# A cross-attention and mixture-of-experts kernel: the order of the projections, score steps and PSUM copies in the attention part

## The edit

TensorE's list takes the turns of the query's stack ahead of V's second tile, the first score step ahead of that tile's second half, a third V quarter behind score step 1, and the turns of the third key tile behind score step 4 (they stood ahead of value step 1). Value step 2 and score step 5 are written out in the list; the loop that follows starts at 3. ScalarE's list has the same copies, squares and exponentials in another order: the first weight block's high part (`split_hi(0)`) comes ahead of `copy_v(1)` and `exps(1)`. One copy, `evacuate(1, 1)`, goes from ScalarE to VectorE. VectorE makes the key weights' second low part ahead of `normed(0)`, sums the squares of the second key tile later, and normalizes the third keys ahead of splitting the second.

```diff
             key_weights_hi(1)
+            squares(1)
             value_weights_hi(0)
-            squares(1)
-            value_weights_hi(1)
             rsqrt_guess(1)
             squares(2)
+            value_weights_hi(1)
+            squares(3)
             evacuate(0, 0)
+            query_hi()
             evacuate(0, 1)
-            squares(3)
-            query_hi()
+            copy_v(0)
+            evacuate(1, 0)
             rsqrt_guess(2)
-            evacuate(1, 0)
-            evacuate(1, 1)
-            copy_v(0)
             exps(0)
+            split_hi(0)
             copy_v(1)
             exps(1)
+            exps(2)
             evacuate(2, 1)
-            split_hi(0)
-            exps(2)
             exps(3)
             copy_v(2)
+            exps(4)
             evacuate(3, 1)
-            for s in range(4, STEPS):
+            for s in range(5, STEPS):
...
             newton_steps(0)
+            key_weights_lo(1)
             normed(0)
             key_parts(0)
-            key_weights_lo(1)
+            sums(1)
             value_weights_lo(0)
-            sums(1)
-            sums(2)
             newton_steps(1)
             normed(1)
             value_weights_lo(1)
             query_lo()
+            sums(2)
             sums(3)
+            evacuate(1, 1)
             newton_steps(2)
             normed(2)
+            normed(3)
             key_parts(2)
-            normed(3)
             key_parts(3)
...
             project_v(1, range(KT // 2))
-            project_v(2, range(1))
             project_v(0, range(KT // 2, KT))
             stack_transposes(1)
-            project_v(1, range(KT // 2, KT))
+            project_v(2, range(1))
             pe.wait_ge(consts, CONSTS_V)
             scores(0)
+            project_v(1, range(KT // 2, KT))
             project_v(2, range(1, 2))
-            stack_transposes(2)
             scores(1)
+            project_v(2, range(2, 3))
             values(0)
             scores(2)
-            stack_transposes(3)
+            stack_transposes(2)
             values(1)
             scores(3)
-            project_v(2, range(2, KT))
+            project_v(2, range(3, KT))
             scores(4)
-            for s in range(2, STEPS):
+            stack_transposes(3)
+            values(2)
+            scores(5)
+            for s in range(3, STEPS):
```

## The computation

```python
# per core: x (100, 512), context (361, 512); 32 heads of 16; 16 experts, hidden 352, top 6
q = layernorm(x) @ Wq.T;  k = context @ Wk.T;  v = context @ Wv.T   # k, v interleaved in a reshape
q, k = rmsnorm(q), rmsnorm(k)                       # per head
attn = softmax(q @ k.T * 16 ** -0.5)
x = x + attn @ v
h = layernorm(x)
cw = top 6 of softmax(h @ gate_w.T)
x = x + sum over e of cw[:, e] * ((silu(h @ w_gate[e].T) * (h @ w_up[e].T)) @ w_down[e].T)
```

## Where the time went without the edit

| what | value |
|---|---|
| measured, median of 3 | 153.99 us |
| the profiled execution's own time | 153.84 us |
| its span on core 3, the slowest (cores 150.1 to 152.0) | 152.0 us |
| TensorE busy | 139.4 us (92%) |
| VectorE busy | 123.2 us (81%) |
| ScalarE busy | 99.0 us (65%) |
| largest groups of the chain that ended last | g_bank 20%, u_bank 20%, y_bank 18% of the span |
| granted TensorE clock, all cores | 0.998 to 1.000 of 2.4 GHz |

### Profiler output for the unedited kernel

One profiled execution on the slowest core, in us unless ns is written; L12 is line 12 of the kernel. 1 busy time (PEld: TensorE's weight loads), 2 busy tenths in 40 slices (PEclk: granted clock), 3 DMA queues, 4 the chain that ended last, 5 costly groups with the idle time before them and its releaser, 6 DMA issues.

```text
span 152.0 us, 2357 instructions; the slowest of 8 cores (150.1 to 152.0 us)
## 1 busy us (share of the span) xinstructions
PE 139.4 (92%) x917; PEld 96.6 (64%) x917; DVE 123.2 (81%) x160; ACT 99.0 (65%) x101; POOL 1.5 (1%) x16
## 2 busy tenths in 40 slices
PE   0989979977899799999999999999999999999992
PEld 0426367646567377777777777777777777777781
DVE  0454967897998889999999989898998989898341
ACT  3045068477999589994949679494959769480210
POOL 2000000000000100000000000000000000000000
PEclk9999999999999999999999999999999999999999
DMA  5999999999300999999999999999999999100001
GB/s 131 211 298 257 348 393 323 306 336 328 140 4 13 334 297 302 306 325 351 321 358 351 338 356 336 330 369 332 347 343 354 341 326 392 71 0 0 0 0 54
DMA packets 6277, 39.23 MB, mean 258 GB/s; under 512 B 692, under 2 KB 892, under 8 KB 2044
## 3 DMA queue, kind: packets, MB, share of 16 engines
q1 hardware_dynamic: 6268, 39.10, 77.0%
HBM read 38.90 MB, written 0.20 MB: 257 GB/s over the span
## 4 chain that ended last, share of the span: by engine, by line
PE 68%; DMA 10%; DVE 8%; ACT 5%; issue 4%; SPq 2%; ACTq 0%
PE g_bank L951 20%; PE u_bank L951 20%; PE y_bank L972 18%; DMA w_v<-in_w_qv 10%; PE at_bank L962 2%; PE acc_bank L860 2%; PE s_bank L841 1%; ACT probs L424 1%; ACT w_hi L382 1%; SPq L311 1%; PE lg_bank L1001 1%; DVE ms L550 1%; PE g_bank L1001 1%; DVE kn L575 1%; DVE wv_lo L636 1%
## 5 line engine op out<-in xcount | busy, mean ns | idle before, releaser
L540 DVE TENSOR_TENSOR w_lo<-raw,w_hi 128x2048 fp32r<-128x2048 f32 x33 | 74.5, 2283 | 0.1
L382 ACT ACTIVATE w_hi<-raw 128x2048 fp32r<-128x2048 f32 x31 | 57.3, 1913 | 0.0
L510 ACT ACTIVATE a_hi<-at_bank 128x400 fp32r<-128x400 f32 x11 | 5.6, 505 | 25.1 <-PE at_bank L962 25.1
L972 PE MATMUL y_bank<-w_hi,a_hi 128*100 128x512 f32 x40 | 15.8, 395 | 0.0
L972 PE MATMUL y_bank<-w_hi,a_lo 128*100 128x512 f32 x40 | 15.7, 393 | 0.0
L972 PE MATMUL y_bank<-w_lo,a_hi 128*100 128x512 f32 x40 | 15.7, 392 | 0.0
L951 PE MATMUL u_bank<-w_hi,h_hi 128*100 128x512 f32 x44 | 14.4, 408 | 0.0
L951 PE MATMUL g_bank<-w_hi,h_hi 128*100 128x512 f32 x44 | 13.9, 396 | 0.3 <-ACT h_hi L493 0.3
L951 PE MATMUL g_bank<-w_lo,h_hi 128*100 128x512 f32 x44 | 13.8, 394 | 0.0
L951 PE MATMUL g_bank<-w_hi,h_lo 128*100 128x512 f32 x44 | 13.7, 393 | 0.0
L951 PE MATMUL u_bank<-w_lo,h_hi 128*100 128x512 f32 x44 | 13.7, 392 | 0.0
(11 more groups left out here) (143 smaller groups left out, 188.3 us busy)
## 6 DMA issues: line engine op xcount, KB each, us to landing
raw<-in_w_moe SPq DMA_DIRECT2D x33, 1024.0 KB, 15.3
ck<-in_ck SPq DMA_DIRECT2D x4, 448.0 KB, 7.7
w_q<-in_w_qv SPq DMA_DIRECT2D x2, 512.0 KB, 11.8
w_v<-in_w_qv SPq DMA_DIRECT2D x2, 512.0 KB, 16.0
head_sb<-in_head SPq DMA_DIRECT2D x1, 352.0 KB, 3.3
out<-x SPq DMA_DIRECT2D x2, 100.0 KB
```

What stands on the lines that cost most here:

```text
L382: nc.scalar.activation(part(u, 0)[:, :, :], raw[raw_index(u)][:, :, :], ACT.Copy).then_inc(hi_made, 1)
L510: nc.scalar.activation(a_parts[j % 2][0][:, :, :].rearrange("p k t -> p (k t)"), at_bank[:, j % 2, 0:FT * N], ACT.Copy).then_inc(a_hi_made, 1)
L540: nc.vector.tensor_tensor(part(u, 1)[:, :, :], raw[raw_index(u)][:, :, :], part(u, 0)[:, :, :].bitcast(F32), ALU.subtract).then_inc(lo_mad ...
L972: last = nc.tensor.matmul(y_bank[0:N, :], a_parts[j % 2][a][:, f, :], part(u, b)[:, f, :], start=(j == 0 and f == 0 and n == 0), stop=(j = ...
```

## On the chip

Slower: a run takes 1.8% more time than it did.

The changed kernel takes 156.93 us (median of 6 runs, 156.26 to 157.3), against 153.94 us for the kernel before, run beside it (153.33 to 154.35). The ratio is 1.0184, with a 95% interval of 1.0157 to 1.0212: 3.0 us slower. It lies outside the forecast range of 152.8 to 154.5 us. The ratio leaves out executions in which one die as a whole ran longer than the other (two of the changed kernel, at 156.85 and 157.11 us).

What follows compares the result with a forecast made beforehand. The prediction took VectorE's splits ahead of `outputs(0)` to bound the experts' start, with TensorE gapless from 57 us. It summed 153.99 - 0.3 = 153.7 us and predicted 153.6 us, range 152.8 to 154.5.

Steps and rivals of the forecast that it cites:

- What limits the start of the experts: Before the experts: VectorE's splits end at about 46.9 to 47.1 us, and `outputs(0)` starts there instead of at 47.29.
- the 2.6 us: First step of the third key tile at about 39.7 instead of 42.31 us, so turned sums some 2.6 us earlier.
- The size and the sign of the rest: Gain reaching the end: at most 0.39 us unless the third turns come earlier; with their shift, 0.2 to 0.4 us.
- The step that failed: From `outputs` to the end: first expert product follows at the same distance, the end with it, 153.99 - 0.3 = 153.7 us.
- only 0.39 us of use for it: At `outputs(0)`: of 2.6 us won on TensorE and ScalarE, the most that reaches the end unless third turns come earlier.
- The forecast way to the slower side: Third turns slip over 1 us behind ScalarE's exponentials and copies; splits, outputs and end follow, to about 154.9 us.

## Afterwards

### Why the prediction was wrong

**The main cause.** The change made TensorE idle just before the experts, and the idle time took away half its clock in their first products. On core 3 the granted clock fell from 1.00 to 0.50 (from 2.4 to 1.2 GHz) at about 52.5 us, and the first two weight blocks with the product of the experts' gate took 9.62 us instead of 6.44. That loss of 3.2 us is more than the 0.82 us by which that core started the experts earlier. With TensorE's two waits filled by products that are thrown away, the changed kernel took 154.24 us instead of 156.93; and the kernel before without its own 8 filler products took 157.5 us instead of 153.96. The Trainium skill, "TensorE: Matmul & The Clock Gate", Part 1, describes a clock gate with two states, 1.2 and 2.4 GHz, the lower one following on too little activity. The trace agrees with that in its two levels, 1.00 and 0.50 of 2.4 GHz.

**What limits the start of the experts: right.** The prediction said that TensorE's turned attention sums would come some 2.6 us earlier and that VectorE's weight splits would swallow nearly all of it. The turned sums of core 3 began at 43.98 instead of 46.61 us, 2.63 us earlier, and VectorE's first reciprocal of the outputs at 46.48 instead of 47.29, right behind its splits. With the turns of the third key tile put ahead of a V quarter and a score step, the experts' transposes began 0.85 to 1.15 us earlier, on every core. That the 2.6 us came out so closely is luck in part: the first step of the third key tile began at 38.91 us, 3.4 us and not 2.6 earlier than before, and counted from the start of the query's projection the turned sums came 0.7 to 2.6 us earlier, depending on the core.

**The size and the sign of the rest: off.** The prediction counted 0.2 to 0.4 us won, from the timeline of core 3 alone, with the turns of the third key tile at 36.7 to 37.1 us. (Its sum ends at 153.7 us and its forecast says 153.6.) On that core they came at 36.38 and it gained 0.82 us, but it was one whose value weights had arrived late in the profiled execution of the kernel before (ScalarE waited 4.4 us for them). Seen from the start of the query's projection, `outputs(0)` began at 30.63 to 30.66 us on four cores of the kernel before and at 30.98 to 31.00 on all cores of the changed one: 0.3 us later, because the turns of the third key tile came 0.9 us later there (20.88 against 20.00). So nothing was won at the slowest core: with TensorE's waits filled, the changed kernel was at 1.0027 of the kernel before (1.0007 to 1.0047), and the cores at full clock had a median span of 151.6 us against 151.5.

**The step that failed.** "The first expert product follows `outputs` at the same distance, and the end with it." The product did start at the same distance (5.43 us behind `outputs(0)` on core 3, 5.44 before), but the end did not follow: the work behind it was taken to cost the same, and its first part cost 9.62 us instead of 6.44. The prediction's own sum held the warning: 2.6 us won on TensorE and only 0.39 us of use for it means over 2 us more of idle time on TensorE (the waits on core 3 grew by 1.94 us). It read that time as lost gain and not as a cost. The kernel before had 8 filler products in that place, and they no longer filled it: on core 3 they ran from 47.57 us, with 1.18 us idle ahead of them and 1.54 us behind, where before one wait of 0.78 us stood.

**The forecast way to the slower side was another one.** It named the turns of the third key tile slipping by more than 1 us, for 154.9 us. They were 0.9 us later on six of the eight cores, and `outputs(0)` on four of them came 0.3 us later for it. That is too little to explain a kernel 3.0 us slower.

**Why the median moved so far.** The time is that of the slowest of eight cores. In the changed kernel 29 of 48 readings (one core in one execution each) were below 0.995, but every execution had at least 3 such cores, so every execution paid. In the changed kernel with only the turns of the third key tile moved earlier, 15 of 88 readings were low, and 10 of 11 executions still had one. A fall that is rare on a core can be the rule for the chip.

### What to carry to other kernels

When time is won on an engine whose successor waits for another engine, write down where the idle time goes and what it does to TensorE's clock; filler products sized for the old wait have to be sized again. Rate a change by the engine that ends the wait last, here VectorE: the changed kernel with the turns of the third key tile moved earlier and 14 instead of 8 filler products took 152.99 us, 0.6% below the kernel before. And read the rows on several cores, as the one with a late transfer shows a wait that the others do not have.

### What the runs showed of the hardware

- The fall does not need one long wait. In the changed kernel the clock of core 3 fell behind waits of 1.18 and 1.54 us with 1.89 us of filler products between them. With the turns of the third key tile moved, it fell on core 0 behind a single wait of 1.44 us, while cores 1, 3 and 5 kept it behind waits of 1.44 and 1.45 us.
- The length of the first wait does not decide it. In one execution of the changed kernel core 1 fell behind waits of 0.40 and 1.54 us, and core 7 kept 1.000 behind 1.64 and 1.54 us.
- It is not the same from run to run: core 2 kept 1.000 in one execution of the changed kernel and had 0.978 in another. The Trainium skill, "TensorE: Matmul & The Clock Gate", says in Part 1 that the gate's watch of the activity runs freely and does not start with the kernel. The scatter fits that, but it is not shown to be the reason. The cores also differ in TensorE's own work: the experts' transposes agree to 0.02 us, but the turns of the second output group lie between 29.49 and 31.07 us behind the start of the query's projection, and why is not known.
- A fall to a mean clock of 0.978 costs about 3 us of span here, in two different lists: the readings at 0.978 have a median span of 154.5 us in the changed kernel, against 151.7 us at full clock, and of 153.6 against 150.5 us with the turns of the third key tile moved. A fall under the filler products costs next to nothing: core 4 of the changed kernel had 0.50 from 48 to 50 us and 1.00 again from 52 us, and its span was 151.3 us.
